# A one-core graph layer: SyncE's single-row lists read from the inputs, ScalarE's row stores in five portions per group, and a tenth column stored by both

### Which function is being tuned?

```python
h = jnp.maximum(_layernorm(x, axis=-1), 0.0)
feat_src = (h @ W2s + b2s).reshape(n, H, F)      # H = 2, F = 32
feat_dst = (h @ W2d + b2d).reshape(n, H, F)
en, ev = feat_src[src], feat_dst[dst]
e = jnp.sum(leaky_relu(en + ev, 0.2) * attn, axis=-1, keepdims=True)
ee = jnp.exp(e - segment_max(e, dst)[dst])
alpha = ee / jnp.maximum(segment_sum(ee, dst)[dst], 1e-09)
msg = softmax(en * r_feat * alpha, axis=-1)
g_sum = jnp.sum(segment_sum(msg, dst), axis=1)
out = x + (h + g_sum) @ W1 + b1
```

### What was edited?

The list of single rows is loaded from `src` and `dst` straight into `single_idx` by four DMAs on ScalarE's queue, ahead of the weights; VectorE multiplies the list by the size of a row in place, and the tensor `src_single` in DRAM goes. The list now has the sources of the short column first and its targets behind them. Column 9 is taken from GpSimd: SyncE stores its rows of partitions 0 to 39, after columns 0 to 5 and before column 64, and ScalarE the 88 others, before columns 6 to 8. ScalarE's generator yields after each store; a group issues 12 stores ahead of its exponential, 19 after it, 2 before the first unit of rows and 5 before the second. SyncE's wait ahead of its row stores is for two row units instead of one. The code for unsorted edges reloads the new list as well.

```diff
...
     ASTORED_AT_ONCE = 32
-    POOL0 = STORED + ASTORED
+    SHARED_COL = STORED + ASTORED
+    SHARED = 40
+    POOL0 = SHARED_COL + 1
+    AT_SHORT = EP * STORED
+    AT_SHARED = AT_SHORT + SHORT
+    AT_ACT = AT_SHARED + EP
+    STORE_ROWS = AT_ACT + EP * ASTORED
     assert C % G == 0 and CA % G == 0 and 0 < SHORT < EP and EARLY <= G
...
+        SINGLE_DMAS = 4
+        def load_single(engine, src_of, dst_of, done):
+            def part(at, of, p0, p1, n, e, step):
+                engine.dma_start(single_idx[0:1, at:at + (p1 - p0) * n].rearrange("a (p c) -> a p c", c=n),
+                                 bass.AP(tensor=of.tensor, offset=of.offset + e, ap=[[0, 1], [step, p1 - p0], [1, n]]),
+                                 allow_slow_non_contiguous=True).then_inc(done, 16)
+            part(0, src_of, 0, SHORT, 1, EDGE0[1], CB)
+            part(SHORT, dst_of, 0, SHORT, 1, EDGE0[1], CB)
+            last = EDGE0[1] + CB - SINGLE
+            part(2 * SHORT, src_of, 0, SHORT, SINGLE, last, CB)
+            part(2 * SHORT + SHORT * SINGLE, src_of, SHORT, EP, SINGLE, last + SHORT * CB - 1, CB - 1)
...
-            sp.wait_ge(s_single_idx, 48)
+            sp.wait_ge(s_far, 2)
...
                 for e, v in enumerate(nodes, e0):
-                    p, side = e // 2, e % 2
+                    p, side = e % SHORT, e // SHORT
                     sp.dma_start(ends[p:p + 1, side, SHORT_COL, :].bitcast(u8), x_bytes[ds(v, ROW_BYTES)]).then_inc(s_short, 16)
...
                                  ).then_inc(s_single_scat, 16)
+            for e0 in range(AT_SHARED, AT_SHARED + SHARED, STORED_AT_ONCE):
+                e1 = min(e0 + STORED_AT_ONCE, AT_SHARED + SHARED)
+                _, nodes = nc.values_load_multi_w_load_instructions(
+                    store_idx[:, e0:e1], engines=[mybir.EngineType.SP], min_val=0,
+                    max_val=(N - 1) * ROW_BYTES, skip_runtime_bounds_check_because="a DMA to NOWHERE is skipped")
+                for p, v in enumerate(nodes, e0 - AT_SHARED):
+                    sp.dma_start(out_bytes[ds(v, ROW_BYTES)], base[p:p + 1, SHARED_COL, :].bitcast(u8), bounds_check="skip_entire_dma"
+                                 ).then_inc(s_single_scat, 16)
             sp.wait_ge(s_row, FIRST3[T0[1]] + 1)
...
                 _, nodes = nc.values_load_multi_w_load_instructions(
-                    store_idx[:, EP * POOL0 + e0:EP * POOL0 + e1], engines=[mybir.EngineType.SP], min_val=0,
+                    store_idx[:, AT_SHORT + e0:AT_SHORT + e1], engines=[mybir.EngineType.SP], min_val=0,
                     max_val=(N - 1) * ROW_BYTES, skip_runtime_bounds_check_because="a DMA to NOWHERE is skipped")
...
                                  ).then_inc(s_single_scat, 16)
-            sp.wait_ge(s_single_scat, 16 * (EP * STORED + SHORT))
+            sp.wait_ge(s_single_scat, 16 * (EP * STORED + SHARED + SHORT))
...
             load_indices(act, 1, src_idx, src, s_src[1])
+            load_single(act, src, dst, s_single_idx)
...
-            act.wait_ge(s_far, 4)
-            act.dma_start(src_single[0:2 * SHORT, :].rearrange("(p c) w -> p (c w)", c=2), src_far[0:SHORT, 0:2]).then_inc(s_single_idx, 16)
-            act.dma_start(src_single[2 * SHORT:2 * SHORT + EP * SINGLE, :].rearrange("(p c) w -> p (c w)", c=SINGLE), src_far[:, 2:2 + SINGLE]
-                          ).then_inc(s_single_idx, 16)
-            act.wait_ge(s_single_idx, 32)
-            act.dma_start(single_idx[:], src_single.rearrange("(a p) w -> a (p w)", a=1)).then_inc(s_single_idx, 16)
             act.wait_ge(s_const, 1)
...
                     ACT.Copy).then_inc(s_contf, 1)
-                next(between, None)
+                store_some(some)
                 act.wait_ge(s_z, t + 1)
...
-            def third_rows(t):
+            def third_rows(t, some=(0, 0)):
                 k, u = block_of(t)
...
                 for i, (c, m) in enumerate(UNITS3[t]):
+                    store_some(some[i])
                     q = FIRST3[t] + i
...
             act.wait_ge(s_scat_far, 2)
-            for c, n in ((0, STORED), (STORED, ASTORED)):
-                act.dma_start(scat_rows[EP * c:EP * (c + n), :].rearrange("(p c) w -> p (c w)", c=n), scat_far[:, c:c + n]
+            for at, p1, c, n in ((0, EP, 0, STORED), (AT_SHORT, SHORT, POOL0, 1), (AT_SHARED, EP, SHARED_COL, 1), (AT_ACT, EP, STORED, ASTORED)):
+                act.dma_start(scat_rows[at:at + p1 * n, :].rearrange("(p c) w -> p (c w)", c=n), scat_far[0:p1, c:c + n]
                               ).then_inc(s_scat_dram, 16)
-            act.dma_start(scat_rows[EP * POOL0:EP * POOL0 + SHORT, :], scat_far[0:SHORT, POOL0:POOL0 + 1]).then_inc(s_scat_dram, 16)
...
                     act.wait_ge(s_store[b], 32 * len(range(b, M, XB)))
-                for e0 in range(0, EP * ASTORED, ASTORED_AT_ONCE):
-                    e1 = min(e0 + ASTORED_AT_ONCE, EP * ASTORED)
+                for e0 in range(AT_SHARED + SHARED, STORE_ROWS, ASTORED_AT_ONCE):
+                    e1 = min(e0 + ASTORED_AT_ONCE, STORE_ROWS)
                     _, nodes = nc.values_load_multi_w_load_instructions(
-                        store_idx[:, EP * STORED + e0:EP * STORED + e1], engines=[mybir.EngineType.Activation],
+                        store_idx[:, e0:e1], engines=[mybir.EngineType.Activation],
                         min_val=0, max_val=(N - 1) * ROW_BYTES, skip_runtime_bounds_check_because="a DMA to NOWHERE is skipped")
                     for e, v in enumerate(nodes, e0):
-                        p, j = e // ASTORED, STORED + e % ASTORED
-                        if e == e0 + (e1 - e0) * 2 // 5:
-                            yield
+                        if e < AT_ACT:
+                            p, j = e - AT_SHARED, SHARED_COL
+                        else:
+                            p, j = (e - AT_ACT) // ASTORED, STORED + (e - AT_ACT) % ASTORED
                         act.dma_start(out_bytes[ds(v, ROW_BYTES)], base[p:p + 1, j, :].bitcast(u8), bounds_check="skip_entire_dma"
                                       ).then_inc(s_act_scat, 16)
-                    yield
+                        yield
+            stored = rows_stored()
+            def store_some(n):
+                for _ in range(n):
+                    next(stored, None)
...
                     nc.scalar.activation(border_er, border_er, ACT.Exp).then_inc(s_bexp, 1)
-                third_exp(t, stored)
-                next(stored, None)
-                third_rows(t)
+                third_exp(t, 12)
+                store_some(19)
+                third_rows(t, (2, 5))
             for _ in stored:
                 pass
-            act.wait_ge(s_act_scat, 16 * EP * ASTORED)
+            act.wait_ge(s_act_scat, 16 * (STORE_ROWS - AT_SHARED - SHARED))
...
-            dve.wait_ge(s_src[1], 16 * IDX_DMAS[1])
+            dve.wait_ge(s_single_idx, 16 * SINGLE_DMAS)
             V.memset(ends[:, :, SHORT_COL, :], 0.0).then_inc(s_far, 1)
-            V.tensor_scalar(src_far[:, 2:2 + SINGLE], src_idx[:, SINGLE0:C], float(ROW_BYTES), None, ALU.mult).then_inc(s_far, 1)
-            V.tensor_scalar(src_far[:, 0:1], src_idx[:, SHORT_COL:SHORT_COL + 1], float(ROW_BYTES), None, ALU.mult).then_inc(s_far, 1)
-            V.tensor_scalar(src_far[:, 1:2], dst_ext[:, EXT0[1] + 1:EXT0[1] + 2], float(ROW_BYTES), None, ALU.mult).then_inc(s_far, 1)
+            V.tensor_scalar(single_idx[:], single_idx[:], float(ROW_BYTES), None, ALU.mult).then_inc(s_far, 1)
             dve.wait_ge(s_border, 16)
...
```

More of the change, by code:

```diff
@@ L23, in gnn_kernel @@
     EP = 128
+    EA = 112
     C = -(-E // EP)
@@ L27, in gnn_kernel @@
     COL0 = (0, CA)
+    SHORT = E - EP * (C - 1)
+    SHORT_COL = CA
     EDGE0 = (0, EP * CA)
@@ L30, in gnn_kernel @@
     CB = COLS[1]
-    SHORT = E - EP * (C - 1)
-    SHORT_COL = CA
-    EA = 112
     EARLY = 4
@@ L183, in gnn_kernel @@
         single_idx = sb("single_idx", [1, 2 * SHORT + EP * SINGLE], i32)
-        src_far = sb("src_far", [EP, 2 + SINGLE], i32)
         scat_far = sb("scat_far", [EP, POOL0 + 1], i32)
@@ L220, in gnn_kernel @@
         sqm = sb("sqm", [PN, MN, F])
-        store_idx = sqm[0:1].rearrange("p n f -> p (n f)")[:, 0:EP * POOL0 + SHORT].bitcast(i32)
+        store_idx = sqm[0:1].rearrange("p n f -> p (n f)")[:, 0:STORE_ROWS].bitcast(i32)
         varm = sb("varm", [PN, MN])
@@ L329, in gnn_kernel @@
         dst_sorted = nc.dram_tensor("dst_sorted", [EP * C, 1], i32, kind="Internal").ap()
-        src_single = nc.dram_tensor("src_single", [2 * SHORT + EP * SINGLE, 1], i32, kind="Internal").ap()
-        scat_rows = nc.dram_tensor("scat_rows", [EP * POOL0 + SHORT, 1], i32, kind="Internal").ap()
+        scat_rows = nc.dram_tensor("scat_rows", [STORE_ROWS, 1], i32, kind="Internal").ap()
         attr_sorted = nc.dram_tensor("attr_sorted", [EP * C, HF], fp32, kind="Internal").ap()
@@ L567, in _ @@
```

(14 more changed lines are left out.)

### What did one profiled run look like?

One profiled execution on the slowest core, in us unless ns is written; L12 is line 12 of the kernel. 1 busy time (PEld: TensorE's weight loads), 2 busy tenths in 40 slices (PEclk: granted clock), 3 DMA queues, 4 the chain that ended last, 5 costly groups with the idle time before them and its releaser, 6 DMA issues.

```text
span 725.5 us, 10314 instructions
## 1 busy us (share of the span) xinstructions
PE 306.9 (42%) x1873; PEld 248.8 (34%) x1873; DVE 494.6 (68%) x798; ACT 182.8 (25%) x278; POOL 547.1 (75%) x577
## 2 busy tenths in 40 slices
PE   0055258649543738383837271545112111113720
PEld 0055247448433636363626251433011111112610
DVE  6844588898968787878787574474875666766540
ACT  1212132232315242424242322132112121131110
POOL 6777777777777777777777777777777777777776
PEclk9986569789766978687969695767555555555555
DMA  5996552342314141414131211100000000000000
GB/s 81 280 185 106 129 131 67 76 126 45 97 14 126 16 126 15 127 15 126 16 98 15 70 18 38 15 13 8 9 9 10 14 14 12 13 13 13 14 13 11
DMA packets 28259, 42.17 MB, mean 58 GB/s; under 512 B 15419, under 2 KB 24686, under 8 KB 24938
## 3 DMA queue, kind: packets, MB, share of 16 engines
q10 hardware_dynamic: 5465, 22.80, 10.6%
q0 software_dynamic: 18272, 8.83, 8.6%
q1 hardware_dynamic: 4457, 9.88, 6.6%
HBM read 26.06 MB, written 16.04 MB: 58 GB/s over the span
## 4 chain that ended last, share of the span: by engine, by line
POOL 75%; issue 24%; DMA 0%; POOLq 0%
POOL ends L605 50%; POOL out_dram L664 25%; DMA src_idx<-in_src_dram 0%; POOLq L688 0%; POOLq L617 0%; POOLq L618 0%; POOLq L659 0%; POOLq L661 0%; POOLq L679 0%; POOLq L653 0%
## 5 line engine op out<-in xcount | busy, mean ns | idle before, releaser
L605 POOL DMA_INDIRECT ends<-in_x_dram,dst_idx x195 | 185.0, 949 | 59.4 <-issue 59.4
L664 POOL DMA_INDIRECT out_dram<-ends,scat_idx x186 | 181.4, 975 | 56.7 <-issue 56.7
L605 POOL DMA_INDIRECT ends<-in_x_dram,src_idx x188 | 178.0, 947 | 59.2 <-issue 57.0
L932 PE MATMUL ps_te<-ident,xce 128*128 128x128 f32 x98 | 27.5, 435 | 146.7 <-DVE xce L1258 131.2
L911 PE MATMUL ps_om<-w_blocks,htm 128*125 128x128 f32 x400 | 75.7, 316 | 0.0
L957 PE MATMUL ps_te<-ident,ends 128*128 128x128 f32 x49 | 15.7, 394 | 131.9 <-ACT ends L796 126.9
L1221 DVE TENSOR_TENSOR xm<-ps_om,xm 125x512 f32<-125x512 f32 x50 | 33.5, 687 | 54.6 <-PE ps_om L911 54.5
L932 PEld LDWEIGHTS ps_te<-ident,xce 128*128 128x128 f32 x98 | 17.5, 217 | 153.9 <-DVE xce L1258 133.6
L911 PEld LDWEIGHTS ps_om<-w_blocks,htm 128*125 128x125 f32 x400 | 64.6, 204 | 0.0
L898 PE MATMUL ps_tm<-ident,xcm 125*128 125x125 f32 x200 | 36.1, 310 | 60.2 <-DVE xcm L1213 49.2
L957 PEld LDWEIGHTS ps_te<-ident,ends 128*128 128x128 f32 x49 | 7.3, 189 | 136.0 <-ACT ends L796 129.4
(11 more groups left out here) (215 smaller groups left out, 825.2 us busy)
## 6 DMA issues: line engine op xcount, KB each, us to landing
ends<-in_x_dram SPq DMA_DIRECT2D x976, 0.1 KB
out_dram<-ends SPq DMA_DIRECT2D x808, 0.1 KB
out_dram<-xm ACTq DMA_DIRECT2D x12, 896.0 KB
xm<-in_x_dram ACTq DMA_DIRECT2D x9, 896.0 KB
out_dram<-ends ACTq DMA_DIRECT2D x384, 0.1 KB
ends<-in_x_dram,dst_idx POOLq DMA_INDIRECT x195, 2.4
ends<-in_x_dram,src_idx POOLq DMA_INDIRECT x188, 2.4
out_dram<-ends,scat_idx POOLq DMA_INDIRECT x186, 2.1
```

The costliest lines, as they stand in the source:

```text
L605: nc.gpsimd.indirect_dma_start(ends[:, side, j, :], None, x, bass.IndirectOffsetOnAxis(ap=idx[:, j:j + 1], axis=0)).then_inc(done, 16)
L664: nc.gpsimd.indirect_dma_start(out, bass.IndirectOffsetOnAxis(ap=idx, axis=0), of, None, bounds_check=largest, oob_is_err=False).then_inc( ...
L932: t = nc.tensor.transpose(ps_te[:, o * EP:(o + 1) * EP], flat(xce[:, side, c + a * G:c + (a + 1) * G, :]), ident[0:EP, 0:EP])
```

### How fast was the old version?

| | us |
|---|---|
| median of 3 runs | 727.58 (727.12 to 727.62) |
| the profiled execution's own time | 727.16 |
| its span in the profile | 725.5 |
| GpSimd (POOL) busy | 547.1 (75%) |
| VectorE (DVE) busy | 494.6 (68%) |
| TensorE (PE) busy | 306.9 (42%) |
| ScalarE (ACT) busy | 182.8 (25%) |
| chain that ended last: POOL's gathers, POOL's row stores, issue | 50%, 25%, 24% of the span |

### Did it help?

The edit cost 1.0% of the run time.

| | before | after |
|---|---|---|
| median, us | 727.6 (727.12 to 727.75, 4 runs) | 735.06 (733.54 to 736.2, 4 runs) |
| ratio | | 1.0104 (95% interval 1.0092 to 1.0117) |
| the profiled execution: its time, its span | 727.16, 725.5 | 734.58, 732.9 |

What follows compares the result with a forecast made beforehand. GpSimd was taken to bound the kernel from first gather to last row store. GpSimd -1.3 us and SyncE 0 to +1.5 over the old end gave about +1.0 us, 728.6 us, range 726.2 to 731.2.

Steps and rivals of the forecast that it cites:

- The step that failed: ScalarE's 88 further row stores: partly fall into waits, rows come some microseconds before GpSimd wants them, so nothing added.
- The first half: ScalarE's 88 further stores fall partly into waits, such as the 1.5 us for the second unit's transposes.
- GpSimd's gain: GpSimd's column stores: one column less moves its end 1.28 us earlier, all the change can win, 0.18%.
- SyncE's end: SyncE's last store: with 40 stores more, issued at 724 to 726 instead of 713.8, span 725 to 727.
- The 40 further stores: SyncE's added rows of column 9, from low partitions where many rows are skipped: about 10 us.
- its row stores were to begin up to 2 us later: Start of SyncE's row stores: later bulk loads push all of SyncE back by up to 2 us.
- The four loads of SyncE's list of single rows: Loads on ScalarE's queue ahead of the weights, for which SyncE waits: estimated 2 us more there.
- the first loads stand behind the bulk loads: SyncE's first 32 single loads, 23 us, queue behind the bulk loads, so a freed wait buys little.
- The strongest way to slower: At SyncE: all 2 us of queue delay stay, 40 stores cost 0.3 us each, 730.9 us; slower overall 0.41.

### Why was the prediction wrong?

**The main cause.** ScalarE reads the addresses of its row stores into registers in lists of 32, and each reading holds its queue for 2.1 to 2.3 us. Before, a group issued 32 stores, so that every list was read in the same place, ahead of the exponential, which waited for VectorE in eight of eleven groups in any case. The change raised the stores of a group to 38 and left the list at 32. The reading then wandered, and in nine of the last eleven groups it stood behind the exponential or between the row units, where TensorE and VectorE wait for ScalarE. The last rows came at 717.5 us instead of 701.5, five of GpSimd's stores waited 9.9 us for rows, and the kernel took 735.06 us instead of 727.6. With one list of 32 read ahead of each exponential, and still 38 stores in a group (six of them into a scratch tensor, so that 66 rows of the output are left out), the rows came at 700.8 and the kernel took 0.9988 times what it took before. With the lists of the kernel before read behind the exponential, and no store added, it took 1.013 times as long.

**The step that failed.** The change gives ScalarE 88 row stores more. The prediction said that these fall partly into waits, that rows come some microseconds before GpSimd wants them, and that nothing need be added. This nothing is the step that failed. The first half held: with each list read ahead of the exponential, the 38 stores cost the groups nothing, and the eleven of them took 172.5 us from the first exponential to the last rows (528.30 to 700.84), against 177.4 before (524.11 to 701.5). What was left out is that stores bring lists with them, and that it matters where in a group a list is read. The slack was also never measured against a delay: it can be read from the trace before. The first rows of the last group were finished near 700.6, and GpSimd, with 12 columns 1.28 us apart still to issue ahead of its last fix-up at 723.0, wanted them at 707.6: 7.0 us, or 5.8 with one column less. The two lines of before, then the same rows after:

```profile
700.17 0.42 DVE L1438 TENSOR_TENSOR ends<-ps_b,ends 128x256 f32<-128x256 f32 x1 [2.95 <-PE ps_b L964]
707.63 0.97 POOL L664 DMA_INDIRECT out_dram<-ends,scat_idx  x1 [0.30 <-issue]
```
```profile
714.33 0.42 DVE L1467 TENSOR_TENSOR ends<-ps_b,ends 128x256 f32<-128x256 f32 x1 [2.37 <-PE ps_b L994]
```

These rows came 14.2 us later. Less the 5.8 of slack that is 8.4, which is what GpSimd's five waits cost it beyond ordinary gaps.

**Why a read of registers sits in the chain.** ScalarE's copy of the running sums, which TensorE transposes to make the rows, stands behind the 19 stores that follow the exponential. The gap before it was the queue's own in six groups, up to 7.7 us, although VectorE's scan had ended by then (2.0 us earlier in the group of 573.5 us). The Trainium skill, page "TensorE: Matmul & The Clock Gate", section "Architectural detail: the array is 16× 32×32, not 1× 128×128", says that ScalarE's queue is strictly first in, first out. The trace agrees: in the group of 573.5 us the copy came 6.27 us after the exponential, behind 19 stores and a list, where 4.3 to 4.8 us were enough in groups without a list.

**GpSimd's gain.** It was said that one column less would bring its end forward by 1.28 us and that this was all to be won. The size of the term holds: GpSimd has 185 column stores instead of 186, each still 0.97 us and 0.30 apart. That its end comes earlier no run shows. With one list of 32 for each group GpSimd waited for no rows, but it began its stores at 484.6 instead of 483.6, and its last column went out at 721.7 as before.

**SyncE's end.** It was said that SyncE would issue its last store at 724 to 726 and could then be last. It did so at 725.2, and with one list of 32 for each group, at 726.0, it was last indeed. That the number came out is in part luck, for the terms inside were off against each other. The 40 further stores were put at about 10 us and took 11.2, from 701.6 to the start of column 64's stores at 712.7, because they too bring lists (here SyncE's readings for them); its row stores were to begin up to 2 us later and began 0.3 earlier:

```profile
L606 SPq TENSOR_LOAD <-sqm x2: 688/1358/2028, 699.4 to 707.8; - x2
```

That beginning also moves from run to run: it was 457.8 in the kernel before and 454.6 with only ScalarE's lists moved in it. The four loads of SyncE's list of single rows, ahead of the weights on ScalarE's queue, were put at 2 us; they took 3.2 us to issue:

```profile
3.17 0.87 ACTq L502 DMA_DIRECT2D single_idx<-in_src_dram  x1
4.06 0.74 ACTq L502 DMA_DIRECT2D single_idx<-in_dst_dram  x1
4.83 1.55 ACTq L502 DMA_DIRECT2D single_idx<-in_src_dram  x2
```

SyncE's wait for the weights grew from 5.2 to 8.8 us, but its wait of 3.5 us for the list went, and its row stores began at 457.5 instead of 457.8. That the first loads stand behind the bulk loads was right too: 32 of them took 24.4 us, as they had taken 23.3. This part of the change therefore moved nothing at the end; with SyncE's list made by way of DRAM again, the changed kernel took 734.29 us, 1.0096 times the kernel before, beside 1.0104 with the new list. In that run SyncE's row stores began at 461.2, later than in either; how much of that the list is worth stays open, since the same beginning moved by 3.2 us where the list was the same.

**The alternative.** The strongest way to slower was looked for at SyncE: 2 us of queue delay and 12 us for 40 stores, given as 730.9 us (from 713.8 these terms, with 1.2 us for the landing, add up to 3.5 us over the old span, so 731.1). It was the wrong engine. The range, 726.2 to 731.2, would have held the kernel with one list of 32 for each group (727.83 us), and did not hold the one that was built.

### What carries over to other kernels?

When DMAs with addresses from registers are spread through an engine's other work, count the reading of the addresses as work of that engine, and tie the length of a list to the number issued in a round; otherwise the reading drifts into the places that others wait for. An engine that is 25% busy can still set the pace: look at what stands in its queue between two dependent steps. Before saying that a delay has room, read the slack of the last rounds, where a delay in each round has added up.

### What was not expected of the hardware?

- Reading 32 addresses into ScalarE's registers took 2.1 to 2.3 us, about as long as seven row stores of 0.3 us.
- Reading 38 with two instructions, 32 and 6, took 8.4 us instead of 2.9 in every second group: the first of the two took about 7.0 us instead of 2.1. The cause was not found.
- A row store that is skipped takes a third of the issue time: while SyncE issued its first 61 row stores (457.5 to 470.0 us), each in 73 to 104 ns, its queue moved no packet. Of the 40 rows of column 9, 30 went out as fast, with a median of 73 ns, and of the 40 of column 64 ten, with a median of 223 ns. With the reading of eight addresses in each, they took 8.96 and 12.5 us.
